# Five of seven key tiles turned on VectorE and moved by DMA, a bank of its own for the rope projections, and new first and last steps, in an eight-core attention and FFN block

## The chip, the cores and the metric

The kernel runs on the eight cores of one Trainium2 chip. Every core runs the same program on its own 256 query rows and there is no traffic between cores. The metric is the device time of the slowest core in microseconds. Before the change it was 426.99 us, the median of 3 runs (426.51 to 427.5).

## The reference, cut to what matters

The input x is (2, 1024, 512), float32. The block is attention, layer norm, a mixture of low-rank experts, layer norm:

```
q, k, v = x @ Wq.T, x @ Wk.T, x @ Wv.T      # 32 query heads, 8 key/value heads, D = 128
q, k = rope(q), rope(k)                      # q*cos + rotate_half(q)*sin
scores = q k^T / sqrt(128);  scores[|i-j| < 128] = -inf
x = layernorm(x + (softmax(scores) @ v) @ Wo.T)
w = sparsemax(x @ W_router.T + b_router)     # 8 experts of rank 16
x = layernorm(x + x @ W_base.T + b_base + sum_e w_e (x @ A_e) @ B_e)
```

A query tile of 128 rows sees seven of the eight key tiles of its sequence: its own is masked out whole, and its neighbours in part.

## The kernel before, in words

**Precision.** Every operand of a product is kept as two float32r parts, hi (a rounded copy) and lo (the rest). A product is three matmuls (`three`, L548): hi·hi, hi·lo, lo·hi. So every tile that TensorE is to read needs a copy (hi, on ScalarE) and a subtraction (lo, on VectorE or GpSimd).

**Steps.** A core has two query tiles (I = 2) and eight key/value groups (G = 8) of four heads: STEPS = 16 steps, one for each (group, query tile). TensorE's order is written out by hand (L779 to L832), and so is that of each other engine; engines meet at semaphores only. In step s stand:
- `scores(s+1, h)` for the four heads of the next step, into ps_s, which holds two heads. `mask_max` on VectorE (L1126) adds the mask, writes a head's 128x896 row of p and its maximum; `exp` on ScalarE (L884) works in place; `invert` on VectorE; `norm` on GpSimd (L453) scales the row.
- `turn_p(s, t)` (L624): four TensorE transposes turn key tile t of p into a bank of ps_t (two banks, in turn); `p_high` (L890) and `p_low` (L1139) split it into pT_hi and pT_lo.
- `times_v(s, t)`: three matmuls into ps_o, over all seven tiles. Then `o_high`, `o_low`, and in the next step `times_wo`, whose sum `add_y` adds to y.
- the projections of coming steps: two "rope" units (each a half of q or k: `first` and `second`) and one value unit. Rope units after the start, value units and times_wo all use the bank ps_m, so each waits until the one before it was read: L813 waits for rope_sin of `first` before the value unit, L803 for y_added before `first`. A rope unit is `times_tables` (three VectorE operations, L1087 to L1089), `rotated` (GpSimd, L434), `qk_high` (ScalarE) and `qk_low` (GpSimd).
- the split of two or three weight pieces: hi on ScalarE (L929), lo on GpSimd (L419, L420).

**Moved tiles.** In steps 1 to 11 (MOVED_STEPS) the last three of the seven tiles (MOVED = 3) don't go through TensorE. `turn_blocks` (L1146) turns all 32x32 blocks of a head's three tiles on VectorE, out of p into p_blocks. `move` on SP then issues 16 DMAs (L354), one for each pair of 32-row block a and block b, that put each block where it belongs in pM_raw. A piece of such a DMA is one tile's four heads, 512 contiguous bytes:

```
sp.dma_start(pM_raw[to, :, a*H*BLOCK:(a+1)*H*BLOCK], p_blocks[rows, :, b].rearrange("p t h r -> p t (h r)"))
```

`moved_high` (ScalarE, L898) waits for all 16 DMAs of the step and copies a tile; `moved_low` (GpSimd, L459) makes its lo part. Heads 0 to 2 of step s+1 are turned at the end of step s, head 3 at the start of step s+1, and the moves follow. Steps 0 and 12 to 15 turn all seven tiles on TensorE. Steps 13 to 15 are "light": they have no projections.

**SP's queue** holds in order the moves of a step and then its weight loads; a load waits until the staging buffer's last piece was split (L332).

**Start.** Nine warm-up matmuls (L757), then the first projections; the hi parts of the first weights are made on GpSimd (L416).

Of the kernel before, what the change touches and what calls it, by code (L numbers as in the profile page):

```python
# [27 lines left out]
P = 128  # L28
# [4 lines left out]
WARM_UP = 9  # L33
BANK = 512


def attention_ffn(nc, xT, x, wq, wk, wv, wo, b_base, b_router, cosT, sinT, edges, inv_ranks, out):
# [39 lines left out]
    MOVED_STEPS = range(1, STEPS - 4)  # L77
# [8 lines left out]
    MOVED = 3  # L86
# [24 lines left out]

    def step_value(s):
        return s + 4 if s + 4 < 4 * PAIRS else None
# [7 lines left out]
    for s in range(STEPS):  # L121
        n, todo = s // 2, []
        if s == STEPS - 3:
            todo += [("wo", G - 1, 0), ("wo", G - 1, 1)]
        elif s == STEPS - 2:
            todo += [("wq", G, 0), ("wq", G, 1)]
        elif s % 2 == 0:
            todo += [("wk", n + 2, 0), ("wo", n, 0), ("wo", n, 1)]
        elif n + 2 < G:
            todo += [("wq", n + 2, 0), ("wq", n + 2, 1)]  # L130
# [10 lines left out]
    high_on_act = [w for w in sum(step_splits, []) if w[:2] != ("wq", G)]  # L141
# [3 lines left out]
    with ctx:  # L145
# [3 lines left out]
        def sem(name):  # L149
# [7 lines left out]
        p = sb("p", [P, 2, H, KEYS])  # L157
# [25 lines left out]
        ps_t = ctx.enter_context(nc.psum_tensor("ps_t", [P, 2, BANK], F32))  # L183
        ps_o = ctx.enter_context(nc.psum_tensor("ps_o", [P, BANK], F32))
        ps_m = ctx.enter_context(nc.psum_tensor("ps_m", [P, BANK], F32))


        p_flat = p[:, :, :, :].rearrange("p a h k -> p (a h k)")
# [3 lines left out]
        p_blocks = sb("p_blocks", [P, MOVED, BLOCKS, H, BLOCK])  # L192
        pM_hi, pM_lo = sb("pM_hi", [P, MOVED, HP], F32R), sb("pM_lo", [P, MOVED, HP], F32R)
# [25 lines left out]
        inverted, normed = sem("inverted"), sem("normed")  # L219
        pT_ready, pT_hi_done, pT_split = sem("pT_ready"), sem("pT_hi_done"), sem("pT_split")  # L220
        blocks_turned, moved, pM_hi_done, pM_split, pM_used = (sem("blocks_turned"), sem("moved"), sem("pM_hi_done"),
                                                               sem("pM_split"), sem("pM_used"))
        o_ready, oT_hi_done, oT_split = sem("o_ready"), sem("oT_hi_done"), sem("oT_split")
# [62 lines left out]
        def startup_bank(r):  # L286
            return (ps_m[:], ps_o[:], free_bank[0], free_bank[2], ps_t[:, 0, :], ps_t[:, 1, :])[r]

        def rope_bank(r):
            return startup_bank(r) if r < 6 else ps_m[:]  # L290
# [13 lines left out]

        def out_bank(s):
# [7 lines left out]
        def turned(i, a):  # L313
            return free_bank[0] if i == 0 else ps_t[:, a, 0:E // 2]
# [10 lines left out]
        def _(sp):  # L325
# [18 lines left out]
            def move(s):  # L344
# [6 lines left out]
                for a in range(BLOCKS):  # L351
                    for b in range(BLOCKS):
                        rows, to = slice(a * BLOCK, (a + 1) * BLOCK), slice(b * BLOCK, (b + 1) * BLOCK)
                        sp.dma_start(pM_raw[to, :, a * H * BLOCK:(a + 1) * H * BLOCK],  # L354
                                     p_blocks[rows, :, b].rearrange("p t h r -> p t (h r)")).then_inc(moved, 16)
# [10 lines left out]
            load(2)  # L366
            load_x(5)
            load_tables(0)
            load(3)
            load_tables(1)  # L370

            sp.dma_start(p[:, 0, 0, 0:2 * I * P], edges).then_inc(edges_in, 16)
# [6 lines left out]
            i = len(start_splits)  # L379
            for s in range(STEPS):  # L380
                if has_moved(s):
                    move(s)
# [5 lines left out]
                for _ in range(len(step_splits[s]) + (2 if s == 0 else 0)):  # L388
# [10 lines left out]
        def _(pool):  # L399
            def split(kind, n, half):  # L400
# [5 lines left out]
                else:  # L406
                    if kind == "wk" and n:
                        pool.wait_ge(proj_ready, rope_at[("k", n - 1, 1)] + 1)
                    if kind == "wv" and n:
                        pool.wait_ge(v_proj, 4 * n)  # L410
                    if kind == "wq" and n:
                        pool.wait_ge(proj_ready, rope_at[("q", n - 1, half)] + 1)
                    pool.wait_ge(*loaded((kind, n, half)))
                    if kind == "wq" and n == G:
                        pool.wait_ge(base_summed, half + 1)
# [1030 lines left out]
```

## Time and profile before

| | |
|---|---|
| profiled execution | 427.28 us, span 425.3 us (slowest of 8 cores, 421.8 to 425.3) |
| granted clock, mean of a core | 0.982 to 0.990 |
| DMA packets | 29663, 36.60 MB; 21568 of them under 2 KB |
| HBM read | 27.01 MB |

What lies outside the span is 2.0 us. TensorE is busy 95% of the span, but a busy TensorE is not one at its peak: matmuls overlap, and the beat at which they start is what counts. A group of instructions is shown with its count, its sum, and the mean of one in ns.

### The profile page before, as it was taken

The numbers are of one execution on the slowest core, as the hardware profiler recorded it, in microseconds if no ns is written. First come the engines' busy times: TensorE is split into PE (matmuls) and PEld (weight loads), VectorE is DVE, ScalarE is ACT, GpSimd is POOL, SyncE is SP. The second block draws the span as 40 slices with busy tenths as digits, with TensorE's granted clock in tenths as the row PEclk, the third lists the DMA queues.
The fourth block names the chain that finished last, engine by engine and source line by source line (L and its number), as shares of the span: only waits on it lengthen the run. The fifth ranks groups of instructions, "written<-read, shape, count | busy, mean of one in ns | idle before, by whom it ended". The sixth has DMA issues, their size and how long they took to land.

```text
span 425.3 us, 6450 instructions; the slowest of 8 cores (421.8 to 425.3 us)
## 1 busy us (share of the span) xinstructions
PE 402.2 (95%) x2302; PEld 343.8 (81%) x2302; DVE 281.4 (66%) x582; ACT 213.4 (50%) x366; POOL 301.5 (71%) x274
## 2 busy tenths in 40 slices
PE   5986999999999999999999999999999997999995
PEld 2875999888888789888888888778888895787785
DVE  3599987857484775758485857747584655765654
ACT  4313466636363655646464546536564644556421
POOL 1492888877696979877797969778697964557800
PEclk8998999999999999999999999999999999899999
DMA  8952031442522244442425243432524120211001
GB/s 195 313 155 56 2 124 52 105 94 46 129 73 53 80 117 100 103 98 43 131 74 124 62 85 91 101 87 43 131 74 125 51 99 2 74 59 42 0 2 49
DMA packets 29663, 36.60 MB, mean 86 GB/s; under 512 B 4160, under 2 KB 21568, under 8 KB 29632
## 3 DMA queue, kind: packets, MB, share of 16 engines
q1 hardware_dynamic: 29632, 36.20, 32.1%
q8 instruction: 18, 0.29, 0.4%
q14 instruction: 13, 0.11, 0.1%
HBM read 27.01 MB, written 0.52 MB: 65 GB/s over the span
## 4 chain that ended last, share of the span: by engine, by line
PE 70%; DVE 9%; SPq 7%; DMA 6%; ACT 3%; issue 3%; POOL 1%; DVEq 0%; ACTq 0%
PE ps_m L550 8%; PE ps_m L552 7%; PE ps_m L551 7%; SPq L354 7%; PE ps_t L624 6%; PE ps_s L550 6%; PE ps_s L552 6%; PE ps_s L551 5%; PE ps_o L653 5%; PE ps_o L650 4%; PE ps_o L651 4%; DMA p<-in_xT 3%; PE ps_m L670 3%; PE ps_m L671 3%; PE ps_m L675 3%
## 5 line engine op out<-in xcount | busy, mean ns | idle before, releaser
L453 POOL TENSOR_SCALAR p<-p,row_inv 128x896 f32<-128x896 f32 x64 | 65.4, 1027 | 56.1 <-DVE row_inv L1134 56.1
L884 ACT ACTIVATE p<-p,neg_max 128x896 f32<-128x896 f32 x64 | 67.0, 1047 | 48.5 <-DVE neg_max L1129 48.4
L890 ACT CAST pT_hi<-ps_t 128x512 fp32r<-128x512 f32 x79 | 44.3, 584 | 61.8 <-PE ps_t L624 61.8
L1126 DVE CUSTOM_DVE_ANT_0 p<-ps_s,mask 128x896 f32<-128x896 f32 x64 | 68.9, 1076 | 3.4 <-PE ps_s L552 3.4
L1139 DVE TENSOR_TENSOR pT_lo<-ps_t,pT_hi 128x512 fp32r<-128x512 f32 x79 | 54.3, 688 | 19.3 <-ACT pT_hi L890 18.3
L550 PE MATMUL ps_s<-k_hi,q_hi 128*128 128x512 f32 (+1 forms) x128 | 50.6, 395 | 3.3 <-DVE q_lo L1112 3.3
L552 PE MATMUL ps_s<-k_hi,q_lo 128*128 128x512 f32 (+1 forms) x128 | 48.1, 376 | 0.0
L551 PE MATMUL ps_s<-k_lo,q_hi 128*128 128x512 f32 (+1 forms) x128 | 47.9, 374 | 0.0
L459 POOL TENSOR_TENSOR pM_lo<-pM_lo,pM_hi 128x512 fp32r<-128x512 f32 x33 | 42.3, 1298 | 5.7 <-ACT pM_hi L898 5.7
L624 PEld LDWEIGHTS ps_t<-ident,p 128*128 128x128 f32 x316 | 38.1, 140 | 9.0 <-POOL p L453 1.6
L624 PE MATMUL ps_t<-ident,p 128*128 128x128 f32 x316 | 45.0, 273 | 0.0
L434 POOL TENSOR_TENSOR rope_a<-rope_a,rope_s 128x512 f32<-128x512 f32 x26 | 33.7, 1295 | 7.3 <-DVE rope_s L1089 7.3
L1119 DVE TENSOR_TENSOR v_lo<-ps_m,v_hi 128x512 fp32r<-128x512 f32 x13 | 9.0, 690 | 43.4 <-ACT v_hi L879 43.4
L898 ACT CAST pM_hi<-pM_lo 128x512 fp32r<-128x512 f32 x33 | 19.4, 620 | 34.9 <-DMA pM_lo<-p_blocks 34.9
L550 PE MATMUL ps_m<-wv_hi,x_hi 128*128 128x256 f32 x104 | 30.6, 295 | 4.1 <-DVE rope_s L1089 4.1
L650 PE MATMUL ps_o<-pT_hi,v_hi 128*128 128x512 f32 x72 | 30.7, 427 | 2.2 <-DVE oT_lo L1152 2.2
L550 PE MATMUL ps_m<-x_hi,wq_hi 128*128 128x256 f32 x112 | 31.9, 285 | 0.0
L552 PE MATMUL ps_m<-x_hi,wq_lo 128*128 128x256 f32 x112 | 31.6, 282 | 0.0
L551 PE MATMUL ps_m<-x_lo,wq_hi 128*128 128x256 f32 x112 | 31.6, 282 | 0.0
L1087 DVE TENSOR_TENSOR rope_a<-ps_m,cos_sb 128x512 f32<-128x512 f32 x27 | 18.2, 674 | 18.5 <-PE ps_m L552 18.5
L550 PEld LDWEIGHTS ps_s<-k_hi,q_hi 128*128 128x128 f32 x128 | 24.8, 193 | 6.9 <-DVE q_lo L1112 3.7
L653 PE MATMUL ps_o<-pT_lo,v_hi 128*128 128x512 f32 x72 | 29.2, 406 | 1.1 <-DVE pT_lo L1139 1.1
(266 smaller groups left out, 1119.8 us busy)
## 6 DMA issues: line engine op xcount, KB each, us to landing
stage<-in_wq SPq DMA_DIRECT2D x18, 512.0 KB, 4.5
pM_lo<-p_blocks SPq DMA_DIRECT2D x176, 48.0 KB, 2.0
stage<-in_wo SPq DMA_DIRECT2D x16, 512.0 KB, 4.4
stage<-in_wk SPq DMA_DIRECT2D x8, 256.0 KB, 4.3
stage<-in_wv SPq DMA_DIRECT2D x4, 512.0 KB, 4.4
p<-in_xT SPq DMA_DIRECT2D x4, 256.0 KB, 6.0
p<-in_xT SPq DMA_DIRECT2D x2, 512.0 KB, 9.1
stage<-in_wv SPq DMA_DIRECT2D x2, 256.0 KB, 6.7
```

Of the source, the lines that this page charges most:

```text
L453: nc.gpsimd.tensor_scalar(p[:, s % 2, h, :], p[:, s % 2, h, :], row_inv[:, s % 2, h:h + 1], 1.0, ALU.mult, ALU.mult).then_inc(normed, 1)
L459: nc.gpsimd.tensor_tensor(pM_lo[:, t - FROM_MOVED, :], pM_raw[:, t - FROM_MOVED, :], pM_hi[:, t - FROM_MOVED, :].bitcast(F32), ALU.subtrac ...
L550: nc.tensor.matmul(out_, a_hi, b_hi, start=first, stop=False)
L551: nc.tensor.matmul(out_, a_hi, b_lo, start=False, stop=False)
L552: return nc.tensor.matmul(out_, a_lo, b_hi, start=False, stop=last)
L624: mm = nc.tensor.transpose(ps_t[:, k % 2, h * P:(h + 1) * P], p[:, s % 2, h, t * P:(t + 1) * P], ident[:])
L650: nc.tensor.matmul(out_bank(s), v_hi[v], hi, start=t == 0, stop=False)
L653: mm = nc.tensor.matmul(out_bank(s), v_hi[v], lo, start=False, stop=t == TV - 1)
L884: nc.scalar.activation(p[:, s % 2, h, :], p[:, s % 2, h, :], ACT.Exp, bias=neg_max[:, s % 2, h:h + 1], scale=SCALE, accum_out=row_sum[:, s ...
L890: nc.scalar.copy(pT_hi[:, k % 2, :], ps_t[:, k % 2, :]).then_inc(pT_hi_done, 1)
L1126: nc.vector.tensor_tensor_reduce(p[:, j, h, :], ps_s[:, h % 2, 0:KEYS], mask[:, s % I, :], 1.0, MASKED, ALU.add, ALU.max, row_max[:, j, h: ...
L1139: nc.vector.tensor_tensor(pT_lo[:, k % 2, :], ps_t[:, k % 2, :], pT_hi[:, k % 2, :].bitcast(F32), ALU.subtract).then_inc(pT_split, 1)
```

## The change: what it does

- MOVED is 5, and the moved steps are 1 to 12: two tiles of a step are turned on TensorE and five by VectorE and DMA. p is laid out by tile, then head, and `turn_blocks` turns in place (p_blocks is gone), a head's 128x640 at once. All four heads are turned in the step before. A DMA now has 20 pieces of 128 bytes in each of 32 rows instead of 3 of 512. The next write into that half of p (`mask_max`, two steps later) waits for the moves.
- The five moved tiles are used last in a step: `times_v` of a step is complete within it. GpSimd makes the lo part of three of them, VectorE of two.
- `norm` of heads 2 and 3 goes to ScalarE, save for steps 14 and 15. All hi parts of weights but the last are made on ScalarE.
- ps_t is one bank; the other becomes ps_r, for the rope projections. Value units and times_wo keep ps_m. Light steps use both banks for turned tiles.
- A weight load is issued between the eighth and the ninth move; loads run one piece ahead, not two.
- Step 12 projects both rope units ahead of its last products; the start has 22 warm-up matmuls, an earlier load of x and the tables, and another order; step 0 and the light steps have programs of their own.

```diff
-WARM_UP = 9
+WARM_UP = 22
-    MOVED_STEPS = range(1, STEPS - 4)
+    MOVED_STEPS = range(1, STEPS - 3)
-    MOVED = 3
+    MOVED = 5
-        p = sb("p", [P, 2, H, KEYS])
+        p = sb("p", [P, 2, TV, H, P])
-        p_blocks = sb("p_blocks", [P, MOVED, BLOCKS, H, BLOCK])
...
         def rope_bank(r):
-            return startup_bank(r) if r < 6 else ps_m[:]
+            return startup_bank(r) if r < 6 else ps_r[:]
+        def pool_heads(s):
+            return range(H) if s and is_light(s - 1) else range(2)
+        POOL_LOWS = range(FROM_MOVED, TV - 2)
+        VECTOR_LOWS = range(POOL_LOWS.stop, TV)
+        def turn_bank(s, t):
+            return ps_r[:] if is_light(s) and t % 2 else ps_t[:]
...
+                of_b = p[:, s % 2, FROM_MOVED:].rearrange("p t h (b r) -> p (t h) b r", b=BLOCKS)
+                for a, b in pairs:
+                    rows, to = slice(a * BLOCK, (a + 1) * BLOCK), slice(b * BLOCK, (b + 1) * BLOCK)
+                    sp.dma_start(pM_raw[to, a].rearrange("p t (h r) -> p (t h) r", r=BLOCK),
+                                 of_b[rows, :, b]).then_inc(moved, 16)
...
                 if has_moved(s):
-                    move(s)
+                    move(s, PAIRS_OF_BLOCKS[:HALF_WAY])
+                    load(i)
+                    i += 1
+                    loads -= 1
+                    move(s, PAIRS_OF_BLOCKS[HALF_WAY:])
...
+            def step(s):                                   # TensorE, steps 1 to 12
+                first, value, second = step_rope(s, 0), step_value(s), step_rope(s, 1)
+                turn_p(s, 0)
+                scores(s + 1, 0)
+                scores(s + 1, 1)
+                turn_p(s, 1)
+                times_wo(s - 1)
+                scores(s + 1, 2)
+                times_v(s, 0)
+                project(first)
+                scores(s + 1, 3)
+                times_v(s, 1)
+                if value is not None:
+                    project_v(value)
+                else:
+                    project(second)
+                for t in range(FROM_MOVED, TV):
+                    times_v(s, t)
+                if value is not None:
+                    project(second)
...
+            def step(s):                                   # ScalarE
+                p_high(s, 0)
+                p_high(s, 1)
+                if before is not None:
+                    qk_high(before)
+                split_high(*todo.pop(0))
+                exp(s + 1, 0)
+                exp(s + 1, 1)
+                split_high(*todo.pop(0))
+                exp(s + 1, 2)
+                if 2 in act_heads(s + 1):
+                    norm(s + 1, 2)
+                for t in range(FROM_MOVED, TV):
+                    moved_high(s, t)
+                exp(s + 1, 3)
+                if value is not None:
+                    v_high(value)
+                if 3 in act_heads(s + 1):
+                    norm(s + 1, 3)
+                qk_high(first)
+                if late_rope(s) is not None:
+                    qk_high(late_rope(s))
+                o_high(s)
+                for w in todo:
+                    split_high(*w)
...
             def turn_blocks(s, h):
-                dve.wait_ge(normed, s * H + h + 1)
-                dve.wait_ge(moved, 16 * BLOCKS * BLOCKS * moved_until(s))
-                nc.vector.transpose(p_blocks[:, :, :, h, :].rearrange("p t b r -> p (t b) r"),
-                                    p[:, s % 2, h, FROM_MOVED * P:].rearrange("p (n r) -> p n r", r=BLOCK))\
-                    .then_inc(blocks_turned, 1)
+                blocks = row(s, h)[:, FROM_MOVED:]
+                dve.wait_ge(*normed_by(s, h))
+                nc.vector.transpose(blocks, blocks).then_inc(blocks_turned, 1)
...
+            def step(s):                                   # VectorE
+                if before is not None and s > 1:
+                    times_tables(before)
+                p_low(s, 0)
+                mask_max(s + 1, 0)
+                mask_max(s + 1, 1)
+                p_low(s, 1)
+                invert(s + 1, 0)
+                add_y(s - 1)
+                invert(s + 1, 1)
+                mask_max(s + 1, 2)
+                if has_moved(s + 1):
+                    turn_blocks(s + 1, 0)
+                    turn_blocks(s + 1, 1)
+                invert(s + 1, 2)
+                times_tables(first)
+                mask_max(s + 1, 3)
+                if has_moved(s + 1):
+                    turn_blocks(s + 1, 2)
+                for t in VECTOR_LOWS:
+                    moved_low(s, t)
+                invert(s + 1, 3)
+                if late_rope(s) is not None:
+                    times_tables(late_rope(s))
+                if value is not None:
+                    v_low(value)
+                if has_moved(s + 1):
+                    turn_blocks(s + 1, 3)
+                o_low(s)
```

## Rows read from the trace of the kernel before

**Rows 1.** Page, part 4: the chain that ended last, shares by engine.
```profile
PE 70%; DVE 9%; SPq 7%; DMA 6%; ACT 3%; issue 3%; POOL 1%; DVEq 0%; ACTq 0%
```

**Rows 2.** Chain of waits: start us, length us, what (x matmuls or transposes).
```profile
72.28 0.88 PE ps_t L624 x8
...
108.99 3.81 DMA pM_lo<-p_blocks
...
175.06 0.44 PE ps_t L624 x4
...
333.22 0.87 PE ps_t L624 x8
```

**Rows 3.** Windows: length, busy (x instructions) of each engine, clock, DMA share, GB/s.
```profile
168.10:191.60 23.50, 23.11 (x123) 19.60 (x122) 15.63 (x34) 12.26 (x21) 19.63 (x17) 1.00 0.37 91
```

**Rows 4.** TensorE timeline of step 5: a rope unit's first matmul, and the next.
```profile
176.57 0.39 PE L550 MATMUL ps_m<-x_hi,wk_hi 128*128 128x512 f32 x1
...
179.34 0.39 PE L650 MATMUL ps_o<-pT_hi,v_hi 128*128 128x512 f32 x1
```

**Rows 5.** Groups by line and shape: busy us, mean ns, idle before.
```profile
L1126 DVE CUSTOM_DVE_ANT_0 p<-ps_s,mask 128x896 f32<-128x896 f32 x64 | 68.9, 1076 | 3.4 <-PE ps_s L552 3.4
L884 ACT ACTIVATE p<-p,neg_max 128x896 f32<-128x896 f32 x64 | 67.0, 1047 | 48.5 <-DVE neg_max L1129 48.4
...
L1139 DVE TENSOR_TENSOR pT_lo<-ps_t,pT_hi 128x512 fp32r<-128x512 f32 x79 | 54.3, 688 | 19.3 <-ACT pT_hi L890 18.3
...
L890 ACT CAST pT_hi<-ps_t 128x512 fp32r<-128x512 f32 x79 | 44.3, 584 | 61.8 <-PE ps_t L624 61.8
L459 POOL TENSOR_TENSOR pM_lo<-pM_lo,pM_hi 128x512 fp32r<-128x512 f32 x33 | 42.3, 1298 | 5.7 <-ACT pM_hi L898 5.7
...
L1146 DVE STREAM_TRANSPOSE p_blocks<-p 128x384 f32<-128x384 f32 x44 | 22.7, 554 | 0.0
...
L898 ACT CAST pM_hi<-pM_lo 128x512 fp32r<-128x512 f32 x33 | 19.4, 620 | 34.9 <-DMA pM_lo<-p_blocks 34.9
```

**Rows 6.** Waits: who waited for whom, us in all, times, longest.
```profile
DVE v_lo L1119 <- ACT v_hi L879: 43.4, 11, 5.4
ACT pM_hi L898 <- DMA pM_lo<-p_blocks: 34.9, 11, 4.9
...
PEld ps_m L550 <- DVE rope_s L1089: 9.1, 12, 0.8
```

**Rows 7.** VectorE timeline at the start: a lo part from SBUF, twice.
```profile
33.52 1.74 DVE L1112 TENSOR_TENSOR q_lo<-rope_a,q_hi 128x512 fp32r<-128x512 f32 x1
...
39.21 0.69 DVE L1112 TENSOR_TENSOR q_lo<-rope_a,q_hi 128x512 fp32r<-128x512 f32 x1
```

**Rows 8.** Page, part 6: DMA issues, KB each, median us to landing.
```profile
pM_lo<-p_blocks SPq DMA_DIRECT2D x176, 48.0 KB, 2.0
```

**Rows 9.** SP timeline: start, length, what it issued.
```profile
14.84 0.47 SPq L373 DMA_DIRECT2D y<-in_x  x1
...
35.12 0.43 SPq L376 DMA_DIRECT2D inv_rank<-in_inv_ranks  x1
...
171.56 11.27 SPq L354 DMA_DIRECT2D pM_lo<-p_blocks  x16
182.87 0.57 SPq L333 DMA_DIRECT2D stage<-in_wk  x1
```

**Rows 10.** Windows: two stretches, one of loads, one of moves.
```profile
2.00:8.00 6.00, 3.15 (x8) 0.91 (x6) 0.89 (x2) 1.35 (x4) 0.64 (x4) 1.00 0.93 223
100.00:105.00 5.00, 5.00 (x30) 4.41 (x29) 4.11 (x10) 3.70 (x6) 3.96 (x6) 1.00 0.38 79
```

**Rows 11.** TensorE timeline around the last steps.
```profile
355.87 0.50 PE L653 MATMUL ps_o<-pT_lo,v_hi 128*128 128x512 f32 x1 [1.09 <-DVE pT_lo L1139]
...
362.11 0.50 PE L650 MATMUL ps_o<-pT_hi,v_hi 128*128 128x512 f32 x1 [2.17 <-DVE oT_lo L1152]
```

**Rows 12.** TensorE timeline at the start.
```profile
35.32 0.57 PE L550 MATMUL ps_s<-k_hi,q_hi 128*128 128x512 f32 x1 [3.28 <-DVE q_lo L1112]
```

More of the change, by code:

```diff
@@ L503, in _ @@
             split(*split_order[6])
-            split(*split_order[7])
-            for s in range(STEPS):
-                more = s + 1 < STEPS
-                before, first, second = step_rope(s - 1, 1), step_rope(s, 0), step_rope(s, 1)
-                late = second if step_value(s) is None else None
-                todo = list(step_splits[s])
-                if before is not None and step_value(s - 1) is not None:
+            def step(s):
+                before, first = left_rope(s - 1), step_rope(s, 0)
+                todo = (split_order[7:8] if s == 0 else []) + step_splits[s]
+                if before is not None:
@@ L528, in _ @@
+                for h in range(2):
+                    norm(s + 1, h)
+                split(*todo.pop(0))
                 if has_moved(s):
-                    for t in range(FROM_MOVED + 1, TV):
+                    for t in POOL_LOWS:
                         moved_low(s, t)
-                if more:
-                    norm(s + 1, 3)
-                if late is not None:
-                    rotated(late)
-                    qk_low(late)
+                rotated(first)
+                qk_low(first)
@@ L808, in _ @@
                     scores(s + 1, 3)
                 times_v(s, 2)
-                if 4 < turned_in(s):
-                    turn_p(s, 4)
-                if first is not None:
-                    pe.wait_ge(rope_sin, first + 1)
-                    if value is not None:
-                        project_v(value)
-                    else:
-                        project(second)
-                if more and not is_light(s):
-                    scores(s + 1, 3)
+                turn_p(s, 4)
@@ L833, in _ @@
+            for s in range(STEPS):
+                if is_light(s):
+                    light_step(s)
+                elif s == 0:
+                    first_step()
+                else:
+                    step(s)
             last_rest(0)
@@ L1270, in _, with first_step @@
             invert(0, 2)
+            invert(0, 3)
             rotated(4)
[L1272 removed]
             times_tables(5)
[L1274 to L1277 removed]
             v_low(3)
             dve.wait_ge(y_in, 16)
[L1281 to L1286 removed]
+            def first_step():
+                p_low(0, 0)
+                qk_low(4)
+                rotated(5)
+                mask_max(1, 0)
+                p_low(0, 1)
+                mask_max(1, 1)
+                qk_low(5)
+                invert(1, 0)
+                p_low(0, 2)
+                times_tables(step_rope(0, 0))
+                invert(1, 1)
+                mask_max(1, 2)
+                p_low(0, 3)
+                turn_blocks(1, 0)
+                p_low(0, 4)
+                turn_blocks(1, 1)
+                v_low(step_value(0))
+                invert(1, 2)
+                p_low(0, 5)
+                mask_max(1, 3)
+                p_low(0, 6)
+                invert(1, 3)
+                times_tables(step_rope(0, 1))
+                turn_blocks(1, 2)
+                o_low(0)
+                turn_blocks(1, 3)
@@ L1345, in _ @@
-                if has_moved(s + 1):
-                    for h in range(H - 1):
-                        turn_blocks(s + 1, h)
+                if more and not has_moved(s - 1):
+                    add_y(s - 1)
+                p_low(s, 5)
+                if not more:
+                    y_low(0, 0)
+                p_low(s, 6)
+            for s in range(STEPS):
+                if is_light(s):
+                    light_step(s)
+                elif s == 0:
+                    first_step()
+                else:
+                    step(s)
```

442 lines of the change are left out of this document (239 added, 203 removed).

## The prediction

> **What bounds the kernel now.** I read the chain of waits first: by engine, 70% of it is TensorE [rows 1], so the question is what TensorE does per step and what it waits for. The chain in order of time then gives the beat: each step begins with a pair of turned tiles, step 1 at 72.28, step 12 at 333.22 [rows 2]. Eleven steps in 260.94 us are 23.72 us a step. The window of step 5 shows TensorE busy for 23.11 of 23.5 us, with its clock granted in full (1.00), and no other engine above 20 [rows 3]. So the middle of the kernel is bound by what TensorE issues, and what is taken from there counts. The timeline shows where it is not: in step 13 two bare waits of 1.09 and 2.17 us [rows 11]. At the start TensorE waits 3.28 us for q's lo part on VectorE [rows 12].
>
> **What is removed.** A tile turned on TensorE is four transposes and takes 0.44 us of its beat (the row at 175.06) [rows 2]. Steps 1 to 11 turn two instead of four: 0.88 us less a step. Step 12 turns two instead of seven: 2.2 us less. With the rope units in their own bank, the value unit no longer waits for the rope before it to be read. That wait is 9.1 us over 12 times, 0.76 each [rows 6], but of TensorE's loads of stationary operands, which run ahead of the matmuls; I take 0.4, and 0 and 0.76 as its ends. Unhindered, a step would be 23.72 - 0.88 - 0.4 = 22.4 us.
>
> **What is added and moved, engine by engine.** ScalarE: two pT_hi at 584 ns become two pM_hi at 620, nothing to speak of; two norms are new, and the nearest row is exp over the same 128x896 at 1047 ns [rows 5]: 2.1 us more on 12.26 [rows 3], some 14.5 of 22.4. GpSimd loses those norms and keeps three pM_lo at 1298 [rows 5]: below its 19.63 [rows 3]. VectorE: four turned heads grow from 128x384 at 554 ns to 128x640, in proportion 923: 1.5 us more; two pT_lo (688 each) go [rows 5]; two pM_lo come. Both their inputs lie in SBUF, and such an operation took 1.74 us while GpSimd was splitting weights and 0.69 when it was not [rows 7]. I take 1.2 each, 0.69 and 1.74 as the ends. In sum VectorE gains 2.5 us (1.5 to 3.6) on 15.63 [rows 3]: 18.1, 19.2 at worst.
>
> All this has room in 22.4 us, but each engine's order is fixed, so I walk the new step from its first turned tile. TensorE: twelve matmuls of 512 columns take 2.77 us [rows 4], 0.23 each, and the other blocks go by their columns: two tiles 0.9, four heads' scores 4.9, times_wo 2.8, two tiles of times_v 1.4, a rope unit 2.8, the value unit 2.8. The first moved tile is wanted at 15.6, the rest 0.69 apart. ScalarE and VectorE, with durations of [rows 5]: the second pT_hi is done at 4.1 (the second tile waits for the first one's pT_lo, and that for three VectorE operations of the rope left over, 2.1); then a rope's hi part 0.6, a weight piece as long as an exp, and two exps with their sums 2.5: 8.3; the third mask_max (1.3) to 9.8, the third exp to 11.1, its reciprocal behind two turned heads to 12.0, the norm to 13.1. The five pM_hi stand behind it. GpSimd makes three lo parts at 1.3: the third is done at 13.1 + 0.6 + 3 x 1.3 = 17.6, and TensorE wants it at 15.6 + 2 x 0.69 + 0.46 = 17.4. VectorE's two come behind a mask_max and a turned head and are just as tight. So I add a stall of 0.5 us a step (0 to 1.0): 22.9 us.
>
> **The moves.** This is the term that no row shows: 16 DMAs a step with 20 pieces of 128 bytes in each of 32 rows (640 pieces, 80 KB) instead of 96 of 512 bytes (48 KB). Two things can limit them.
> SP's issue: 16 in 11.27 us, with one held up, and about 0.63 each as a rule (0.59 and a gap); a load of 256 pieces took 0.47 and one of 128 pieces 0.43 [rows 9]. From below 0.63; from above, 0.04 us for 128 more pieces is 0.17 for 544 more, 0.80.
> The queues: in a stretch with nothing but moves the 16 DMA engines are busy 0.38 at 79 GB/s [rows 10], so 0.38 x 16 x 5 us over 395 KB, 772 pieces: 39 ns for one of 512 bytes. At the start, with pieces of 2 KB, 0.93 x 16 x 6 us over 653 pieces is 137 ns. A line through both gives 14 ns for 128 bytes; by bytes alone it is 10 ns; if a small piece costs what one of 512 does, 39. One engine gets 40 pieces a DMA: 0.40, 0.58 or 1.56 us.
> I take D = 0.70 us a DMA: the line's 0.58 lies under the issue, and the issue lies between 0.63 and 0.80. A step's moves then need 16 x 0.70, the weight load between them 0.6 [rows 9] and, after the last issue, 1.4 us (2.0 to landing less its issue [rows 8]) to 3.8 where a load follows at once [rows 2]: T = 13.2 to 15.6.
>
> They hang in a loop. From the landing: five pM_hi 3.1, exp of head 3 1.2, v_hi 0.6, its norm 1.0, its turned blocks 0.9, all from [rows 5], and some 1.0 for VectorE's lo parts ahead of the reciprocal and for hops: 7.8 us until SP may issue the next step's moves. So a step can't be shorter than T + 7.8 = 21.0 to 23.4, level with TensorE's 22.9. ScalarE's waits for the moves (34.9 us in 11 steps [rows 6]) cost nothing before; afterwards exp, v_hi, a norm and o_hi of the same step queue behind them, and times_wo and the next moves wait for these.
>
> **The rest.** Step 12 has 2.2 us less to turn. In step 13 the two waits come from the last rope unit, which stood at the end of step 12 and now stands ahead of its products: 3.3 us [rows 11]. Start: 13 more warm-up matmuls lie beside the wait for x; x and the tables come earlier, q's weights later. Step 0 keeps seven turned tiles, now through one bank, and gets two qk_low and a rotation of the start onto a VectorE that was nearly full. I take nothing for start and step 0 together, with +3 and -5 as ends (3.28 of wait could go [rows 12]).
>
> **The sum.** Steps 1 to 11: 11 x (22.9 - 23.72) = -9.0. Step 12 -2.2, step 13 -3.3. From the profiled execution's 427.28 that is 412.8; it stands 0.3 above the median, so 412.5 us, with 404 to 420 as this case's own range (11 x 0.5 on the stalls, 3 to 5 on the start).
>
> **Rivals.**
> *The moves set the pace, and the kernel is slower.* Same loop, larger D. For: there are 6.7 times as many pieces, of a quarter of the size. Against: the line through two sizes, and an issue that hardly grew with pieces. With a landing of 2.6 us the loop takes 16 D + 11.0. It passes TensorE's 22.9 at D = 0.74, and the whole turns slower than before at a step of 24.0 (12 x 0.28 against the 3.3 of step 13), D = 0.81. At D = 1.0 a step is 27.0 and the kernel 12 x 3.3 - 3.3 slower: 463. At 1.56, the price of a 512-byte piece, 36.0 and some 571.
> The Trainium skill (DMA: Bandwidth & Descriptors, section Specifications) names 512 bytes as the least transfer for line rate and says that below it the engine reads, modifies and writes. By that rule a piece costs no less than the larger one and the time would be the 571 above. The same page (section Why small descriptors are slow) excepts transfers within SBUF, and no run here shows a 128-byte piece.
> *VectorE's order takes the gain.* With lo parts at 1.74 and the tables of the next rope unit late, the second turned tile and times_wo wait: one more us a step, 23.7, and only the end's 5.5 us and the start's spread remain: 421.5, within 417 to 430. For: it would be busy for 19 of 23 us in a fixed order. Against: it idled 43.4 us in 11 waits for v_hi alone [rows 6].
> *No new stall and a quicker start:* 22.4 us a step and 4 us less at the start, 403.
>
> **How the numbers follow.** Forecast 0.56; VectorE's order 0.16; moves set the pace 0.25; better than 404, 0.03. The range 404 to 434 holds the first two and about a third of the third. Less than 0.2% (0.85 us) can't be told from no change here. Faster: 0.56, 0.10 of VectorE's case and 0.03, so 0.69; same 0.04; slower 0.27.
>
> **What would show it.** Right: steps that begin every 22.5 to 23.3 us; moves of 0.6 to 0.8 us each on SP; ScalarE's wait for the moves short, and no wait of TensorE for pM_hi; its largest new waits for pM_lo; step 13 without bare waits. Wrong: SP solid with moves for 18 us or more and TensorE waiting for pM_hi (the first rival); TensorE waiting for pT_lo or oT_lo behind a full VectorE (the second), or a first step that begins later than before.

## The result: 5 us faster where 14.5 were forecast

The changed kernel takes 421.62 us (419.37 to 423.99, four runs) beside 426.75 for the kernel before: ratio 0.989, 95% interval 0.986 to 0.992. The forecast was 412.5: right in sign and inside its range of 404 to 434, but above the 404 to 420 that it gave as this case's own, and the gain is a third of the forecast one. The runs of one kernel now differ more (4.6 us beside 1.2), and so do the cores of one run (410.0 to 420.7 us). Times and ratios here leave out executions in which the cores of one die ran at a lower clock than the others.

The page of the changed kernel, slowest core: engines (busy, share), the main DMA queue (packets, MB, share of 16 engines) and the chain of waits by engine.

```profile
PE 395.0 (94%) x2207; PEld 329.7 (78%) x2207; DVE 316.9 (75%) x583; ACT 245.3 (58%) x400; POOL 279.0 (66%) x243
...
q1 hardware_dynamic: 135872, 43.28, 51.4%
...
PE 29%; SPq 26%; DVE 16%; DMA 11%; POOL 7%; ACT 6%; issue 5%; ACTq 0%; DVEq 0%
```

TensorE held 70% of the chain [rows 1] and now holds 29%; SP's queue, which issues the moves, holds 26%, their landing most of DMA's 11%. TensorE has less to do, but the kernel waits for something else.

TensorE's timeline, first turned tile of steps 1, 2 and 12 (start, duration), before and then changed:

```profile
72.12 1.03 PE L624 MATMUL ps_t<-ident,p 128*128 128x128 f32 x8
...
95.48 1.03 PE L624 MATMUL ps_t<-ident,p 128*128 128x128 f32 x8
...
333.06 1.04 PE L624 MATMUL ps_t<-ident,p 128*128 128x128 f32 x8
```

```profile
69.27 0.60 PE L682 MATMUL ps_t<-ident,p 128*128 128x128 f32 x4
...
97.65 0.60 PE L682 MATMUL ps_t<-ident,p 128*128 128x128 f32 x4
...
333.46 0.60 PE L682 MATMUL ps_t<-ident,p 128*128 128x128 f32 x4
```

Step 1 starts 2.9 us earlier, but takes 28.4 us instead of 23.4. Steps 2 to 11 take 23.58 instead of 23.76 each, and from step 12 on it is 87.2 us instead of 92.2. So the start gives 2.9 us and the end 5.0; steps 1 to 11, where a gain of 9.0 was forecast, are 3.3 longer. In the mean of the eight cores the start gives 2.6, step 1 costs 5.0, steps 2 to 11 give 5.0 and the end 4.9.

Step 1 is the first with moves. They can't be issued before VectorE has turned its heads in step 0, so the first of them comes 3.1 us behind the step's first turned tile, where in step 2 it comes 2.0 ahead of it. SP's timeline, and TensorE's first product on a moved tile of step 1, with its wait in brackets:

```profile
72.42 5.41 SPq L394 DMA_DIRECT2D pM_lo<-p  x8
...
95.63 5.25 SPq L394 DMA_DIRECT2D pM_lo<-p  x8
```

```profile
88.79 0.50 PE L706 MATMUL ps_o<-pM_hi,v_hi 128*128 128x512 f32 x1 [2.16 <-ACT pM_hi L994]
```

One round of the loop of moves on this core: SP's issues, ScalarE's pM_hi with its wait in brackets, VectorE's lo parts, the last turned head, and the next burst.

```profile
212.85 5.25 SPq L394 DMA_DIRECT2D pM_lo<-p  x8
218.14 0.61 SPq L373 DMA_DIRECT2D stage<-in_wq  x1
218.85 6.29 SPq L394 DMA_DIRECT2D pM_lo<-p  x8
...
228.44 2.71 ACT L994 CAST pM_hi<-pM_lo 128x512 fp32r<-128x512 f32 x5 [0.76 <-DMA pM_lo<-p]
...
230.66 3.27 DVE L1290 TENSOR_TENSOR pM_lo<-pM_lo,pM_hi 128x512 fp32r<-128x512 f32 x2
233.85 0.15 DVE L1274 RECIPROCAL row_inv<-row_sum 128x1 f32<-128x1 f32 x1
...
235.11 0.84 DVE L1285 STREAM_TRANSPOSE p<-p 128x640 f32<-128x640 f32 x1 [0.52 <-ACT p L980]
...
235.99 5.26 SPq L394 DMA_DIRECT2D pM_lo<-p  x8
```

A burst is issued in 12.3 us, 3.3 more pass until pM_hi, 2.7 go to pM_hi and 4.8 until the next burst: 23.1 us, and TensorE's work fits into less. Over the eleven rounds of this core issue and landing take 14.7 to 17.5 us, 16.0 in the mean, and the other 7.5 hardly vary: 23.55 from burst to burst. Where the moves land early, TensorE sets the step, as in this window (length, busy of PE, PEld, DVE, ACT, POOL, clock):

```profile
168.10:190.50 22.40, 22.36 (x117) 18.72 (x116) 18.06 (x33) 14.12 (x23) 18.63 (x15) 1.00 0.56 96
```

The bursts on either side of it are 22.28 us apart. On the least delayed core the bursts are 22.7 us apart in the mean. Below, a step is the time from one burst's first issue to the next one's.

### The profile page after: what moved, and what is told of

Its sections match the earlier page's. It is cut to its first block, busy times and chain, and to the rows that moved or that the text cites. A ratio compares the mean times of both kernels' runs of the same rounds, so it can differ in the third digit from the quotient of the medians.

```text
span 420.7 us, 6315 instructions; the slowest of 8 cores (410.0 to 420.7 us)
## 1 busy us (share of the span) xinstructions
PE 395.0 (94%) x2207; PEld 329.7 (78%) x2207; DVE 316.9 (75%) x583; ACT 245.3 (58%) x400; POOL 279.0 (66%) x243
## 4 chain that ended last, share of the span: by engine, by line
PE 29%; SPq 26%; DVE 16%; DMA 11%; POOL 7%; ACT 6%; issue 5%; ACTq 0%; DVEq 0%
SPq L394 23%; DMA pM_lo<-p 9%; DVE pM_lo L1290 6%; POOL pM_lo L500 3%; PE ps_t L682 3%; PE ps_s L594 3%; DVE p L1285 3%; PE ps_s L596 3%; PE ps_s L595 3%; ACT pM_hi L994 2%; DMA p<-in_xT 2%; PE ps_o L709 2%; ACT p L980 2%; PE ps_o L706 2%; PE ps_o L707 2%
## 5 line engine op out<-in xcount | busy, mean ns | idle before, releaser
L974 ACT ACTIVATE p<-p,neg_max 128x896 f32<-128x896 f32 x64 | 66.6, 1042 | 10.3 <-DVE neg_max L1269 10.1
L1266 DVE CUSTOM_DVE_ANT_0 p<-ps_s,mask 128x896 f32<-128x896 f32 x64 | 69.3, 1083 | 1.6 <-PE ps_s L596 0.9
L500 POOL TENSOR_TENSOR pM_lo<-pM_lo,pM_hi 128x512 fp32r<-128x512 f32 x36 | 50.6, 1437 | 19.4 <-ACT pM_hi L994 19.3
L1285 DVE STREAM_TRANSPOSE p<-p 128x640 f32<-128x640 f32 x48 | 39.9, 839 | 9.9 <-ACT p L980 5.8
L1290 DVE TENSOR_TENSOR pM_lo<-pM_lo,pM_hi 128x512 fp32r<-128x512 f32 x24 | 37.8, 1613 | 8.3 <-ACT pM_hi L994 8.3
L493 POOL TENSOR_SCALAR p<-p,row_inv 128x896 f32<-128x896 f32 x36 | 36.4, 1022 | 10.6 <-DVE row_inv L1274 10.6
L980 ACT ACTIVATE p<-p,row_inv 128x896 f32<-128x896 f32 x28 | 29.0, 1044 | 24.6 <-DVE row_inv L1274 24.6
L459 POOL TENSOR_TENSOR wq_lo<-stage,wq_hi 128x512 fp32r<-128x512 f32 x18 | 23.9, 1325 | 29.5 <-ACT wq_hi L1025 29.3
L709 PE MATMUL ps_o<-pM_lo,v_hi 128*128 128x512 f32 x60 | 26.8, 447 | 8.7 <-POOL pM_lo L500 8.5
L594 PE MATMUL ps_r<-x_hi,wq_hi 128*128 128x256 f32 x112 | 32.0, 286 | 1.3 <-DVE rope_s L1226 1.3
L1279 DVE TENSOR_TENSOR pT_lo<-ps_t,pT_hi 128x512 fp32r<-128x512 f32 x43 | 29.5, 686 | 4.8 <-ACT pT_hi L986 4.2
L596 PE MATMUL ps_r<-x_hi,wq_lo 128*128 128x256 f32 x112 | 31.7, 283 | 0.0
L595 PE MATMUL ps_r<-x_lo,wq_hi 128*128 128x256 f32 x112 | 31.6, 283 | 0.0
L1224 DVE TENSOR_TENSOR rope_a<-ps_r,cos_sb 128x512 f32<-128x512 f32 x27 | 18.6, 687 | 17.2 <-PE ps_r L596 15.9
```

Of the source, the lines that this page charges most:

```text
L500: nc.gpsimd.tensor_tensor(pM_lo[:, :, j], pM_raw[:, :, j], pM_hi[:, :, j].bitcast(F32), ALU.subtract).then_inc(pM_split, 1)
L594: nc.tensor.matmul(out_, a_hi, b_hi, start=first, stop=False)
L595: nc.tensor.matmul(out_, a_hi, b_lo, start=False, stop=False)
L596: return nc.tensor.matmul(out_, a_lo, b_hi, start=False, stop=last)
L974: nc.scalar.activation(row(s, h), row(s, h), ACT.Exp, bias=neg_max[:, s % 2, h:h + 1], scale=SCALE, accum_out=row_sum[:, s % 2, h:h + 1]). ...
L980: nc.scalar.activation(row(s, h), row(s, h), ACT.Copy, scale=row_inv[:, s % 2, h:h + 1]).then_inc(normed_last, 1)
```

## Experiments

Theory A: the loop of moves sets the pace. Theory B: VectorE's order does, with its lo parts at 1613 ns (and GpSimd's at 1437).

### Is it the loop?

**Head 3 earlier.** Only the order is changed.

```diff
-                for t in VECTOR_LOWS:
-                    moved_low(s, t)
-                invert(s + 1, 3)
+                moved_low(s, VECTOR_LOWS[0])
+                invert(s + 1, 3)
+                moved_low(s, VECTOR_LOWS[1])
+                if has_moved(s + 1):
+                    turn_blocks(s + 1, 3)
...
```

> In the changed kernel the loop from one burst of moves to the next is, on its slowest core, 16.0 us of moves and landing (mean), 2.7 of pM_hi and 4.8 from the last pM_hi to the next burst, 23.55 in all. Here only the order is changed: head 3's reciprocal stands between VectorE's two lo parts and its blocks are turned right behind them; ScalarE normalises head 3 ahead of v_hi. Theory A (the loop of moves sets the pace): the 4.8 become 4.0 to 4.2, because the turned head no longer comes last and only TensorE's last product on the moved tiles is still waited for; step 22.8 to 23.0, time 413 to 416 us. Theory B (the slow lo parts of VectorE and GpSimd set the pace, wherever the moves stand): the lo parts are where they were, no change, 420 to 423 us.

415.2 us (0.974, 0.970 to 0.977). In rounds that wait for the moves, the 4.8 us became 4.2 to 4.3; steps are 22.55 us in the mean of all cores instead of 23.14. On the slowest core the step is 23.0. Theory A, in place and in size.

**Twelve moves**

```diff
-            PAIRS_OF_BLOCKS = [(a, b) for a in range(BLOCKS) for b in range(BLOCKS)]
-            HALF_WAY = 8
+            PAIRS_OF_BLOCKS = [(a, b) for a in range(BLOCKS) for b in range(3)]
+            HALF_WAY = 6
```

> Four of the 16 moves of each step are left out (the last quarter of the partitions of the moved tiles keeps zeros, so the values are wrong); all engines do what they did. Theory A: the burst takes 9.2 to 10 instead of 12.1 to 14.3 us, the loop is 20 us, TensorE's own 22.2 to 22.5 set the step; 11 steps give back 11 to 14 us, 407 to 411 us, and ScalarE no longer waits for the moves. Theory B: the step stays at 23.5 and the time at 420 to 423 us.

408.5 us (0.958, 0.954 to 0.962); steps of 22.18 us. ScalarE's wait for the moves, 17.0 us in 11 rounds of the changed kernel, is one of 1.0:

```profile
ACT pM_hi L994 <- DMA pM_lo<-p: 1.0, 1, 1.0
```

VectorE and GpSimd do all they did, so theory B falls.

**The load behind the moves**

```diff
-            HALF_WAY = 8
+            HALF_WAY = 16
```

> The load that stood after the eighth move stands after the sixteenth. Theory A, with the load as what holds up the second half (6.0 to 6.3 us against 5.3 for the first): the burst takes 10.7 to 11.5 instead of 12.1 to 14.3, the step falls to 22.4 to 22.8 and the time to 411 to 415 us, unless the load, some 6 us later, makes ScalarE's and GpSimd's splits late. Rival: the moves land late because all 16 queues are full, not because of the load; then the landing behind the last move grows by what the burst gives up and the time stays within 419 to 424 us. Theory B: 420 to 423 us.

461.5 us (1.081, 1.074 to 1.089). The bursts do shrink, to 10.8 us, and a weight load in the middle costs a burst some 1.7 us (12.6 less 10.8, its own issue of 0.6 included); but the load now comes so late that ScalarE, whose order has the weight's hi part ahead of pM_hi, waits for it (core 2):

```profile
ACT wq_hi L1025 <- DMA stage<-in_wq: 44.0, 8, 10.9
ACT wo_hi L1025 <- DMA stage<-in_wo: 30.4, 6, 6.0
```

pM_hi starts 8.0 us after the last issue and the step is 26.5 us: the "unless" of the expectation.

### Is it the pieces?

**512 bytes in a piece**, as many bytes and moves:

```diff
-                    sp.dma_start(pM_raw[to, a].rearrange("p t (h r) -> p (t h) r", r=BLOCK),
-                                 of_b[rows, :, b]).then_inc(moved, 16)
+                    sp.dma_start(pM_raw[to, a], by_head[rows, :, b]).then_inc(moved, 16)
```

> As many moves of as many bytes, but each row of a tile is moved in pieces of 512 bytes instead of 128 (the key columns arrive in the wrong place, so the values are not those of the reference; the work of every engine is the same). If the small pieces make the landing late, the 2.0 to 4.4 us from the last issue to the first pM_hi become 1.5 to 2.0 and the bursts at most 12.2; the step then is TensorE's 22.3 to 22.6 and the time 407 to 412 us. If issue alone and the loads from memory decide, the burst stays at 12.1 to 14.3, the landing at 2 to 4.4 and the time at 419 to 423 us. Theory B: 420 to 423 us.

409.8 us (0.960, 0.957 to 0.964). The second half of a burst, behind the load, is issued as fast as the first, and ScalarE hardly waits. SP's timeline of a burst, then ScalarE's wait in the view of waits (us in all, times, longest):

```profile
185.70 5.11 SPq L394 DMA_DIRECT2D pM_lo<-p  x8
190.85 0.59 SPq L373 DMA_DIRECT2D stage<-in_wo  x1
191.54 5.29 SPq L394 DMA_DIRECT2D pM_lo<-p  x8
```

```profile
ACT pM_hi L993 <- DMA pM_lo<-p: 0.7, 1, 0.7
```

Bursts take 11.0 us instead of 12.6, the last move lands 2.0 us after the last issue instead of 2.9, and steps take 22.21. It is TensorE's own pace, and within 3 us of the time that was forecast.

**64 bytes in a piece**, twice as many pieces (the source is cut in halves of a block):

```diff
+                    half = slice(b // 2 * 40, b // 2 * 40 + 40)
+                    sp.dma_start(pM_raw[to, a].rearrange("p t (n r) -> p (t n) r", r=BLOCK // 2),
+                                 halves[rows, half, b % 2]).then_inc(moved, 16)
```

> As many moves of as many bytes in pieces of 64 bytes, twice as many (the key columns arrive in the wrong place, so the values are wrong). If a piece has a price of its own and the queues are nearly full with pieces of 128 bytes, the moves go at about twice the time: 18 to 20 us a burst with its landing grown too, steps of 28 to 31 us, 480 to 510 us. If bytes decide and not pieces: no change, 419 to 424 us.

472.3 us (1.111, 1.106 to 1.116), below the range expected; bursts of 17.2 us, steps of 27.3. A burst in two rows:

```profile
101.56 6.29 SPq L395 DMA_DIRECT2D pM_lo<-p  x8
...
108.75 8.35 SPq L395 DMA_DIRECT2D pM_lo<-p  x8
```

So a piece has a price of its own: from the first issue of a burst to its last landing 13.0 us with 512 bytes, 15.5 with 128, 19.6 with 64. (To pM_hi it is 14.1, 15.5 and 19.6: with 512 bytes the moves have landed before ScalarE comes to them.) By these times an additional piece costs some 5 ns in the first step (2.5 us x 16 engines / 7680) and some 6 in the second (4.1 us x 16 / 10240), an estimate.

**Longer pieces with the right values: heads innermost**

```diff
-        p = sb("p", [P, 2, TV, H, P])
+        p = sb("p", [P, 2, TV, P, H])
```

> The heads become the innermost dimension of the rows p (tile, key, head instead of tile, head, key), so that what one move takes of one row is 512 bytes in a piece instead of four times 128; VectorE, ScalarE, GpSimd and TensorE's weight loads then read and write p at every fourth number, and TensorE reads pM_hi and pM_lo that way. If the pieces of 128 bytes were what made the bursts long and nothing runs slower at that stride: bursts of 11.0 to 11.3 us, step 22.2 to 22.5, 407 to 412 us, as with the long pieces of the kernel before this. If the stride costs an engine something (the row maximum 1083 ns, exp 1042, turned blocks 839, the products on pM_hi 409), each 10% on VectorE's four rows and turns is 0.8 us of a step in which it has 3 to 4 to spare, so nothing; 10% on TensorE's 15 products of 0.23 us at their beat is 0.35 us a step: 411 to 416 us.

485.7 us (1.140, 1.138 to 1.142). The bursts were as short as hoped (5.01 and 5.07 us for the halves of one); the engines were not. Groups (busy, mean ns):

```profile
L973 ACT ACTIVATE p<-p,neg_max 128x896 f32<-128x896 f32 x64 | 125.8, 1971 | 17.0 <-DVE neg_max L1268 16.8
L1265 DVE CUSTOM_DVE_ANT_0 p<-ps_s,mask 128x896 f32<-128x896 f32 x64 | 115.2, 1801 | 0.7 <-PE ps_s L595 0.2
L492 POOL TENSOR_SCALAR p<-p,row_inv 128x896 f32<-128x896 f32 x36 | 68.8, 1931 | 16.5 <-DVE row_inv L1273 16.5
L708 PE MATMUL ps_o<-pM_lo,v_hi 128*128 128x512 f32 x60 | 39.5, 658 | 2.2 <-POOL pM_lo L499 2.2
```

With neighbouring keys these took 1042, 1083, 1022 and 447 ns. The expectation had bounded the stride at 10%; it was 66 to 89% on the first three.

> The heads innermost, and the order of the first run here (head 3's reciprocal between VectorE's lo parts, its turn right behind them). Theory A: with bursts of 11 us the loop is 20.5 to 21.0 us and TensorE's own 22.3 set the step in both, so the order adds nothing or 1 us at most: 406 to 412 us, within 1.5 us of the kernel with the heads innermost alone.

486.5 us (1.142, 1.140 to 1.144): the order makes no difference to that.

**Pairs of heads innermost**, on the order of the first run and 9 warm-up products (below):

```diff
-        p = sb("p", [P, 2, TV, H, P])
+        p = sb("p", [P, 2, TV, H // 2, P, 2])
...
-        pM_hi, pM_lo = (sb(name, [P, BLOCKS, MOVED, H * BLOCK], F32R) for name in ("pM_hi", "pM_lo"))
+        pM_hi, pM_lo = (sb(name, [P, MOVED, H // 2, BLOCKS, 2 * BLOCK], F32R) for name in ("pM_hi", "pM_lo"))
```

> The order of the first run, 9 warm-up products, and two of the four heads innermost in p (tile, pair of heads, key, head of the pair): a move takes 256 bytes in a piece instead of 128, and the engines read and write p at every second number (8 bytes) instead of every fourth (16 bytes), where exp had gone from 1042 to 1971 ns. If the price is one of reading and writing at less than two numbers within 16 bytes, nothing is slower here, the bursts take 11 to 11.6 us and the time is 405 to 410 us, at or below the 411.3 of the order and 9 products alone. If any stride has a price, exp and the row maximum take 1.3 us or more and the time is 420 to 450 us.
> The Trainium skill (SBUF — State Buffer) says that two accesses within a line of 16 bytes are wanted for full bandwidth; by that the time would be 405 to 410 us.

448.1 us (1.049, 1.047 to 1.051), a miss. Every second number is nearly free for ScalarE and free for VectorE, but not for TensorE, which reads pM that way as the moving operand:

```profile
L974 ACT ACTIVATE p<-p,neg_max 128x896 f32<-128x896 f32 x64 | 71.9, 1127 | 10.4 <-DVE neg_max L1269 10.0
L1266 DVE CUSTOM_DVE_ANT_0 p<-ps_s,mask 128x896 f32<-128x896 f32 x64 | 69.3, 1083 | 1.3 <-PE ps_s L596 0.9
L709 PE MATMUL ps_o<-pM_lo,v_hi 128*128 128x512 f32 x60 | 38.5, 641 | 0.2 <-POOL pM_lo L500 0.2
```

Fifteen products a step, 0.23 us more each (641 instead of 409 at best) in 12 steps are 41 us, more than the 37 by which it is above the same kernel without pairs (steps of 25.4 us beside 22.25). A layout that gives TensorE neighbouring numbers again (pM_hi written out of pairs) was not tried.

### Why do they land late? The 13 warm-up products

**9 products instead of 22**, as before the change:

```diff
-WARM_UP = 22
+WARM_UP = 9
```

> 9 warm-up products instead of 22 at the start, as before the change. If they are what keeps the granted clock at 1.00 until 40 us (0.83 and 0.50 in 30 to 40 us before the change), the first turned tile comes at 48 to 51 us instead of 46.6 and the time is 422 to 426 us. Rival: step 1 waits for its own moves, and these for step 0's VectorE, not for the first turned tile; or the loads make the start anyway: the time stays within 420 to 423 us. If the new order of the start keeps TensorE busy by itself, the clock stays at 1.00 with 9 as well.

413.4 us (0.973, 0.967 to 0.979): below the times of all its cases. Step 1's moves start where they did (70.7 to 72.9 us; 71.2 to 73.9 with 22) and the granted clock in 30 to 40 us is 1.00 on every core with both, as the last case had it; the steps are shorter, 22.51 us instead of 23.14. So it was repeated beside the changed kernel on one chip, with the order crossed:

> The changed kernel itself, beside the three that follow, on one chip. The kernel with 9 warm-up products had taken 413.4 us where the changed kernel had taken 421.6, with steps of 22.4 to 22.7 instead of 22.7 to 23.6 us, though the two differ only in the first 6 us. If it is a matter of the chip or of the moment (how long the moves take to land behind the loads from memory), the changed kernel takes 412 to 417 us here too. If the 13 further products matter, it takes 419 to 424 us again.

> The changed kernel with 9 warm-up products, a second time, beside the changed kernel on the same chip. If the chip or the moment decides: within 2 us of it. If the warm-up decides: 412 to 415 us, and 6 to 9 us below it.

> The order of the first run here (head 3's reciprocal between the two lo parts, its turn behind them) with 22 warm-up products, beside the changed kernel on the same chip. Theory A (the loop of moves sets the pace in most steps): 3 to 7 us below the changed kernel if that takes 419 to 424 us; 1 to 4 us below it if it takes 412 to 417, where fewer steps wait for the moves. Theory B: no difference.

> That order and 9 warm-up products. If both act, each on its own part: 408 to 412 us. If the warm-up only seemed to act because of the chip: the same as the kernel with the order alone, within 1.5 us.

| on one chip | 22 products | 9 products |
|---|---|---|
| order of the change | 422.1 (0.988, 0.986 to 0.991) | 413.8 (0.970, 0.968 to 0.973) |
| head 3 earlier | 415.0 (0.972, 0.969 to 0.975) | 411.3 (0.964, 0.963 to 0.966) |

Not the chip, then: 13 products in the first 8 us cost 8 us, in steps that start 70 us later, and less where the loop has been given room. Order and 9 products together beat both kernels, by 3.6% and 2.6%.

What differs later in the trace is the place of one packet. On a DMA queue of its own (q8) 16384 bytes of instructions come about once a step. The DMA view of a short window in two kernels, the changed one first (its pM_hi of this round started at 228.44, above), then the repeated one with 9 products, with ScalarE's timeline of the same round (columns: packets, MB, share of 16 engines; packets of one engine overlap, so a share can exceed 100%):

```profile
core 7 of [0, 1, 2, 3, 4, 5, 6, 7], span 420.7 us
...
q1 hardware_dynamic: 2704, 0.46, 119.0%
q8 instruction: 1, 0.02, 2.4%
```

```profile
core 7 of [0, 1, 2, 3, 4, 5, 6, 7], span 410.5 us
...
q1 hardware_dynamic: 144, 0.26, 55.4%
q8 instruction: 1, 0.02, 2.8%
```

```profile
224.70 2.71 ACT L994 CAST pM_hi<-pM_lo 128x512 fp32r<-128x512 f32 x5 [0.15 <-DMA pM_lo<-p]
```

The first window is 224 to 228 us, full of moves that are landing; the second 226 to 228, behind the landing, where only a load is under way. To tell the number of instructions from the start's time, products of two columns were added:

```diff
+            for i in range(13):
+                mm = nc.tensor.matmul(free_bank[0][:, 0:2], mask[:, 0, 0:P], mask[:, 0, P:P + 2], start=True, stop=True)
```

The places of the packet in the next four texts are 12 us too early, counted from another zero.

> 9 warm-up products of 512 columns as before the change, and 13 of two columns behind them: as many instructions on TensorE as in the changed kernel, the start's first 6 us as with 9. In the traces TensorE's next instructions come as one packet of 16384 bytes a step on a DMA queue of their own; with 22 products it comes 1 to 4 us into the burst of moves, with 9 at 6 to 9 us, near the load in its middle; from the seventh step on the moves then land 3 to 4.5 us after the last issue, with 9 products 2 to 3. Theory I (where that packet falls decides how late the moves land): 419 to 423 us, as with 22 products. Theory S (the warm-up's time, and with it the start, decides): 412 to 416 us, as with 9.

> 22 warm-up products and 13 of two columns: the packet of instructions comes some 4 us earlier in each step than in the changed kernel, so 3 us ahead of the burst to its first move. Theory I: it is out of the way of most moves, 412 to 417 us. Theory S: the changed kernel's 420 to 424 us.

> 9 warm-up products and 6 of two columns: the packet comes 4 to 6 us into the burst. Theory I: between the two, 413 to 420 us. Theory S: 412 to 416 us.

> 22 warm-up products and 26 of two columns: the packet comes some 8 us earlier in each step than in the changed kernel, in the stretch between the landing of one burst and the start of the next, where no move is under way. Theory I: 411 to 415 us. Theory S: the changed kernel's 420 to 424 us.

> 22 warm-up products and 52 of two columns. The places of the instruction packet given for the four runs before were counted from another zero than the bursts, 12 us off: set right, it comes 12 to 14 us after a burst's first move in the changed kernel (just ahead of the last landing), 16 to 18 with 9 products (behind it), 10 to 13 with 13 short ones, about 10 with 26. Over these runs the time from the first move to pM_hi is 15.7 to 15.9 us where the packet comes at 12 to 15 us and 14.9 to 15.2 where it comes earlier or later. With 52 short products it should come at 5 to 9 us, where moves are still issued behind it and the queues have time to even out. Theory I: 14.8 to 15.2 us, 412 to 417 us in time. Rival (a packet anywhere within the burst costs the same, and only one behind the landing is free): 15.6 to 16 us, 419 to 423 us.

| TensorE's instructions as with | us | ratio (95%) | packet, us after the first move (median) | first move to pM_hi, us |
|---|---|---|---|---|
| 9 products, repeated | 413.8 | 0.970 (0.968 to 0.973) | 17.2 | 14.9 |
| 15 (9 and 6 short) | 418.1 | 0.979 (0.976 to 0.982) | 15.8 | 15.2 |
| 22 (9 and 13 short) | 422.7 | 0.989 (0.985 to 0.994) | 13.7 | 15.8 |
| 22, repeated | 422.1 | 0.988 (0.986 to 0.991) | 13.5 | 15.4 |
| 35 (22 and 13 short) | 420.9 | 0.986 (0.984 to 0.988) | 12.1 | 15.6 |
| 48 (22 and 26 short) | 416.8 | 0.976 (0.973 to 0.980) | 10.3 | 15.2 |
| 74 (22 and 52 short) | 419.6 | 0.982 (0.978 to 0.986) | 9.4 | 15.4 |

The last two columns are over the 12 bursts of all 8 cores of one execution. The row of 9 and 13 short settles the first question: the number of TensorE's instructions costs the time, the start's time nothing.

How it does so is less sure. Theory I forecast two of the five times rightly (422.7 and 418.1); 420.9, 416.8 and 419.6 lie above its ranges. Over the bursts of the twelve kernels with 16 moves of 128-byte pieces and the load between them, 1152 in all, the time to pM_hi exceeds 16 us in 37% of the 388 in which the packet comes 12 to 15 us after the first move (mean 15.8), in 8% of the 227 at 9 to 12 (15.3) and in 1% of the 492 later (14.9); in the rest it comes earlier. So where the packet falls goes with how late the moves land, but no run moved the packet alone, and that it holds them up is not shown. What it does when it comes early is open: the last kernel, expected to be free of it, gave 419.6, nearer its rival, with its latest bursts in the second and third moved step (16.9 and 15.9 us). The kernel with 512-byte pieces doesn't decide it: its packet comes at 14.1 us (median), when its moves have mostly landed.

## Why the prediction was wrong, point by point

- **What is removed: right.** Where the moves are in time, a step is 22.2 to 22.3 us; 22.4 was forecast.
- **The engines' work: right.** In the window above VectorE has 18.06 us (18.1 forecast), ScalarE 14.12 (14.5), GpSimd 18.63 (below 19.63). Turned heads took 839 ns (923), VectorE's lo parts 1613 (1200, with 1740 as the end); they cancel in part.
- **The stall of 0.5: wrong, too large.** With 512-byte pieces TensorE waits 1.6 us for pM_lo in 12 steps. Its 8.5 us in 16 waits in the changed kernel come from late moves.
- **D = 0.70: right.** In the round above eight moves take 5.25 us, 0.66 each, and the eight behind the load 6.29, 0.79 each: 0.72 over both. The line's 14 ns for a piece came out too: a packet of 128 bytes takes 14.6 ns in the mean of the trace.
- **The rest of the loop, 7.8 us: right.** 2.7 and 4.8.
- **T = 13.2 to 15.6: the term that was mis-sized.** It measured 16.0 on the slowest core (14.7 to 17.5), 15.5 over all. The prediction had taken issue and landing from rows in which the queues had room (a DMA share of 0.37 and 0.38 [rows 3, rows 10]; it is 0.68 in the round above). With 10240 pieces a step the half behind the load takes 0.9 us longer than the first, and the last landing comes 2.9 us after the last issue, 1.7 in the kernel before. The loop of 21.0 to 23.4 was set beside TensorE's 22.9 as if its upper half could not come; it came as 23.55. This is where steps 2 to 11 lost their gain: 1.8 us on the slowest core instead of 8.2.
- **"13 more warm-up matmuls lie beside the wait for x": a step that failed.** They were costed at nothing, and cost 8 us, most of it through T. With 9 the same kernel has T = 14.9, inside the bounds, and takes 413.4 and 413.8 us where 412.5 was forecast. That it comes so near is partly luck: steps 2 to 11 take 22.5 us, not 22.9, and the start is 2.8 us shorter, and a step 1 of 28.1 takes most of that back.
- **Step 1 counted as one of eleven like steps: a step that failed.** "11 x (22.9 - 23.72)" gives it a gain of 0.8 us; it lost 5.0. The trace shows its moves starting late and TensorE waiting behind them (2.16 us for pM_hi); that this is the cause is argued, as no run turned the heads of step 1 earlier. In the mean of the cores step 1 takes 28.4 us, 28.1 with 9 products and 26.7 with 512-byte pieces.
- **The end: right.** 5.0 us instead of 5.5; of step 13's two waits [rows 11] none is left, but one of 1.31 for q_lo is new.
- **Start and step 0, taken at 0: inside the stated ends.** The first turned tile comes 3.8 us earlier (46.62 instead of 50.37), and step 0 is 0.9 longer.
- **The rivals.** The moves did set the pace, at a price below the one that the first rival had needed to decide (a step of 24.0). VectorE's order was the wrong culprit that gave the right number, 421.5.

The Trainium skill (DMA: Bandwidth & Descriptors, Specifications) was weighed as a price of 512 bytes for any smaller piece, 571 us. The runs bear out its direction, each smaller piece lengthening the burst, but not that price: 128-byte pieces made the 13.0 us from first issue to last landing 15.5. Nor were these moves free of a price per piece for lying within SBUF.

The Trainium skill (Runtime: NRT & Kernel Launch, section Instruction fetch mechanics) says that an engine refills its instructions in 16 KiB blocks on a DMA queue of its own and calls the cost mostly hidden. The packets of 16384 bytes agree; that TensorE's number of instructions moved the time by 8 us in a kernel bound by its moves does not, though no run shows that the refill itself is what costs it.

## What to carry to other kernels

When a loop over several engines and a transfer comes out level with the bounding engine, forecast the step by the slower end of the loop: the slowest core decides, and it meets the bad end. Walk the first round of such a loop by itself: it has no round before it in which its input was made ready. Count the pieces of a transfer, not its bytes alone. Work put where an engine is idle need not be free: here its number of instructions, not its time, went with later landings of the moves. Try two or three counts of instructions before judging such an edit.

## What the runs showed of the hardware

- Thirteen products of two columns, which take 0.47 us together at the start, changed the time by 9 us (422.7 with 9 and 13 short, 413.8 with 9), with the rest of the kernel the same. The two ran on two chips; against the kernel before on the same chip they are 0.989 and 0.970.
- At every fourth number (16 bytes) exp took 1971 ns instead of 1042 and the row maximum 1801 instead of 1083; at every second (8 bytes) 1127 and 1083. TensorE's products with a moving operand at 8 bytes took 641 ns instead of 409, about as much as at 16 (658). The Trainium skill (SBUF — State Buffer, Specifications (TRN2)) asks for at least two accesses in each line of 16 bytes for the full bandwidth; ScalarE and VectorE agree, TensorE does not.
- Moves within SBUF of the same 80 KB each took 13.0 us a burst in pieces of 512 bytes, 15.5 in pieces of 128 and 19.6 in pieces of 64, from the first issue to the last landing.
